# The reciprocal root of the query and key norms on GpSimd instead of VectorE

**Profiler page.** One profiled execution on the slowest core, in us unless ns is written; L12 is line 12 of the kernel. 1 busy time (PEld: TensorE's weight loads), 2 busy tenths in 40 slices (PEclk: granted clock), 3 DMA queues, 4 the chain that ended last, 5 costly groups with the idle time before them and its releaser, 6 DMA issues.

```text
span 884.1 us, 10982 instructions; the slowest of 8 cores (870.2 to 884.1 us)
## 1 busy us (share of the span) xinstructions
PE 752.6 (85%) x3882; PEld 316.2 (36%) x3882; DVE 526.2 (60%) x846; ACT 480.8 (54%) x1006; POOL 154.1 (17%) x172
## 2 busy tenths in 40 slices
PE   3697988786879887999879888878997989899988
PEld 2454544542345321334323213223333433333434
DVE  6556477769954568775454867676777463521201
ACT  1365444131545544676663545557774565889672
POOL 3102332023220022210002111231111002411000
PEclk9979996797999997999999969999999999999989
DMA  7955356500330200527514030635303020430000
GB/s 198 315 163 166 82 179 143 88 1 0 60 61 1 39 10 1 137 43 98 106 63 80 1 59 2 83 63 99 49 1 49 1 37 2 95 48 2 1 0 24
DMA packets 37085, 58.60 MB, mean 66 GB/s; under 512 B 6375, under 2 KB 25191, under 8 KB 35747
## 3 DMA queue, kind: packets, MB, share of 16 engines
q1 hardware_dynamic: 31798, 43.87, 25.2%
q0 software_dynamic: 2064, 10.88, 4.2%
q10 hardware_dynamic: 3168, 3.15, 1.1%
HBM read 46.03 MB, written 11.80 MB: 65 GB/s over the span
## 4 chain that ended last, share of the span: by engine, by line
PE 61%; DVE 20%; ACT 10%; issue 5%; DMA 4%; SPq 0%; POOL 0%; ACTq 0%; DVEq 0%
PE ps L772 13%; PE ps L760 11%; DVE maxima L1394 10%; PE ps L736 7%; PE ps L926 6%; PE ps L824 6%; ACT arena L1120 4%; PE ps L939 4%; DMA k_stage<-in_x 3%; PE ps L894 2%; PE ps L861 2%; PE ps L885 2%; PE ps L873 1%; PE ps L994 1%; PE ps L857 1%
## 5 line engine op out<-in xcount | busy, mean ns | idle before, releaser
L1394 DVE TENSOR_REDUCE maxima<-ps 128x2 f32<-128x1024 f32 x256 | 310.4, 1223 | 157.5 <-PE ps L736 156.8
L1120 ACT ACTIVATE arena<-ps 128x512 f32<-128x512 f32 x512 | 276.4, 599 | 182.4 <-PE ps L760 180.6
L760 PE MATMUL ps<-q_stage,k_stage 99*128 99x512 bf16 x512 | 165.4, 401 | 24.3 <-ACT arena L1120 13.9
L736 PE MATMUL ps<-k_max,q_max 64*128 64x512 bf16 x512 | 105.8, 412 | 47.5 <-DVE maxima L1394 37.3
L772 PE MATMUL ps<-arena,v_stage 128*32 128x512 f32 x1024 | 142.5, 630 | 0.0
L760 PEld LDWEIGHTS ps<-q_stage,k_stage 99*128 99x128 bf16 x512 | 35.6, 98 | 178.9 <-ACT arena L1120 93.7
L640 POOL TENSOR_TENSOR arena<-arena,tab 128x256 f32<-128x256 f32 x48 | 33.9, 735 | 321.8 <-issue 188.9
L824 PE MATMUL ps<-wqkv,xT 128*128 128x512 f32 x148 | 74.4, 628 | 7.1 <-issue 2.4
L736 PEld LDWEIGHTS ps<-k_max,q_max 64*128 64x128 bf16 x512 | 24.7, 94 | 144.6 <-DVE maxima L1394 90.8
L674 POOL TENSOR_TENSOR e_sb<-e_sb,rsum 128x512 f32<-128x512 f32 x38 | 39.4, 1038 | 171.0 <-DVE rsum L1486 171.0
L926 PE MATMUL ps<-e_sb,w 128*128 128x256 f32 (+3 forms) x240 | 60.3, 394 | 2.1 <-ACT e_sb L1176 2.1
(11 more groups left out here) (148 smaller groups left out, 748.8 us busy)
## 6 DMA issues: line engine op xcount, KB each, us to landing
k_stage<-k_parts SPq DMA_DIRECT2D x96, 128.0 KB, 5.3
k_parts<-k_stage SPq DMA_DIRECT2D x16, 384.0 KB, 4.0
k_max<-k_parts SPq DMA_DIRECT2D x48, 128.0 KB, 5.9
v_in<-v_tiles SPq DMA_DIRECT2D x16, 256.0 KB, 6.1
k_stage<-in_x ACTq DMA_DIRECT2D x6, 512.0 KB, 5.4
wqkv<-in_wqkv POOLq DMA_DIRECT2D x2, 1536.0 KB, 10.7
w<-in_w POOLq DMA_DIRECT2D x2, 1364.0 KB, 10.5
v_tiles<-v_in SPq DMA_DIRECT2D x4, 512.0 KB, 4.7
```

Of the source, the lines that this page charges most:

```text
L736: ins = mm(ps[:, bank + rg, :], q_max[r, hg % 2, hp, w * P:w * P + P], k_max[r, hp, ch * CQ:ch * CQ + CQ], start=True, stop=True)
L760: mm(ps[:, score_bank(hg, jt, h), :], k_stage[0:KALL, k % RING, h, at:at + P], q_stage[0:KALL, hg % 2, h, :], start=True, stop=True).then_ ...
L1120: nc.scalar.activation(probs[:, e % PROBS, :], ps[:, score_bank(hg, jt, h), :], ACT.Exp).then_inc(a_exp, 1)
L1394: v.tensor_reduce(maxima[:].rearrange("p (r x) c -> p r x c", r=2)[:, :, hp * QW + w, ch:ch + 1], ps[:, bank:bank + 2, :], AX.X, ALU.max). ...
```

**Starting point.**

- time, median of 3 runs: 884.52 us (884.28 to 885.44)
- profiled execution: 885.96 us, span of its slowest core 884.1 us
- TensorE busy: 752.6 us (85%)
- VectorE busy: 526.2 us (60%), 846 instructions
- ScalarE busy: 480.8 us (54%)
- GpSimd busy: 154.1 us (17%), 172 instructions
- chain that ended last: TensorE 61%, VectorE 20%, ScalarE 10%

**Computes.**

```python
xn = layernorm(x)                                   # x: 4096 x 256
y  = x + attn(xn) + ffn(xn)
# attn: 16 heads of 16, softmax over all 4096 keys, then an output projection
# ffn: two layers of local attention (8 heads of 64, windows of 128) and a gated MLP:
def layer(x, ...):
    qkv = shift_token(x) @ wqkv
    q, k, v = heads(qkv)
    q = q / clip(norm(q, axis=-1), 1e-12) * qs      # one norm for each token and head
    k = k / clip(norm(k, axis=-1), 1e-12) * ks
    q, k = rotary_xpos(q, k)
    x = x + local_attention(q, k, v) @ wo
    h = layernorm(shift_token(x)) @ w1 + b1
    return x + (a * gelu(g)) @ w2 + b2
```

**Modification.** The clamp of `ss` and its reciprocal root leave VectorE. GpSimd does them in five instructions: maximum with 1e-24, power -0.5 (a tensor of exponents is filled once), and one Newton step (square, times the sum, times -0.5 plus 1.5, times the root). They stand in GpSimd's stream behind the rotation of both windows. VectorE's scaling of the queries waits for them, its next sums of squares wait for the clamp. The scale factor of VectorE's version falls away, and the layer norms keep that version.

```diff
-        newton = sb("newton", [P, 2 * 2 * LH])
+        floored = sb("floored", [P, 2 * 2 * LH])
+        root = sb("root", [P, 2 * 2 * LH])
+        exponents = sb("exponents", [P, 2 * 2 * LH])
+        newton = sb("newton", [P, 4])
...
+            g.memset(exponents[:], -0.5)
...
-                pool.wait_ge(v_rn, 2 * t + 2)
+                pool.wait_ge(v_ss, WIN0[t + 1])
+                g.tensor_scalar(floored[:], ss[:], 1e-24, None, ALU.max).then_inc(g_floor, 1)
+                pool.wait_ge(g_floor, t + 1)
+                after(pool, v_q, ATT0[t])
+                g.tensor_tensor(rn[:], floored[:], exponents[:], ALU.pow).then_inc(g_root, 1)
+                pool.wait_ge(g_root, 4 * t + 1)
+                g.tensor_tensor(root[:], rn[:], rn[:], ALU.mult).then_inc(g_root, 1)
+                pool.wait_ge(g_root, 4 * t + 2)
+                g.tensor_tensor(root[:], root[:], floored[:], ALU.mult).then_inc(g_root, 1)
+                pool.wait_ge(g_root, 4 * t + 3)
+                g.tensor_scalar(root[:], root[:], -0.5, 1.5, ALU.mult, ALU.add).then_inc(g_root, 1)
+                pool.wait_ge(g_root, 4 * t + 4)
+                g.tensor_tensor(rn[:], rn[:], root[:], ALU.mult).then_inc(g_rn, 1)
+                pool.wait_ge(g_rn, t + 1)
...
-            def rsqrt(y, x, t, between=lambda step: None, done=None):
+            def rsqrt(y, x, t, between=lambda step: None):
 
                 nonlocal rsqrt_calls
-                last = RSQRT_STEPS if done is None else RSQRT_STEPS - 1
                 before, steps = rsqrt_calls, 0
-                rsqrt_calls += last
+                rsqrt_calls += RSQRT_STEPS
...
             def squares(t, i):
                 j = 0 if modes(t)[i] >= ATTN else 1
                 dve.wait_ge(a_sq, win(t, i) + 1)
+                after(dve, g_floor, t)
                 v.tensor_reduce(ss[:, (2 * i + j) * LH:(2 * i + 2) * LH], sq[:, j * INNER:].rearrange("p (h d) -> p h d", d=LD),
                                 AX.X, ALU.add).then_inc(v_ss, 1)
...
-            def norms(t, between):
-                dve.wait_ge(v_ss, WIN0[t + 1])
-                v.tensor_scalar(ss[:], ss[:], 1e-24, RSQRT_SCALE, ALU.max, ALU.mult).then_inc(v_rn, 1)
-                dve.wait_ge(v_rn, 2 * t + 1)
-                after(dve, g_qkr, WIN0[t])
-                rsqrt(rn[:], ss[:], newton[:], between, v_rn)
-
             def q_over_norms(t, i):
                 if modes(t)[i] < ATTN:
                     return
                 dve.wait_ge(v_add, win(t, i) + 1)
-                dve.wait_ge(v_rn, 2 * t + 2)
+                dve.wait_ge(g_rn, t + 1)
...
                 if quarter == 3:
-                    if r == 5:
-                        norms(t, between)
```

More of the change, by code:

```diff
@@ L405, in build @@
         v_outw, t_yT, a_yT, t_y, v_y = (sem(x) for x in ("v_outw", "t_yT", "a_yT", "t_y", "v_y"))
-        g_tab, g_rot, g_qkr, g_carry, g_res = (sem(x) for x in ("g_tab", "g_rot", "g_qkr", "g_carry", "g_res"))
+        g_tab, g_rot, g_floor, g_root, g_rn, g_qkr, g_carry, g_res = (
+            sem(x) for x in ("g_tab", "g_rot", "g_floor", "g_root", "g_rn", "g_qkr", "g_carry", "g_res"))
         v_zero, t_x, v_xTc, v_xT, t_qk, t_vv, a_qk, a_sq, a_v = (
             sem(x) for x in ("v_zero", "t_x", "v_xTc", "v_xT", "t_qk", "t_vv", "a_qk", "a_sq", "a_v"))
-        v_ss, v_rn, v_rsq, v_add, v_q, t_qkT, a_qkT = (
-            sem(x) for x in ("v_ss", "v_rn", "v_rsq", "v_add", "v_q", "t_qkT", "a_qkT"))
+        v_ss, v_rsq, v_add, v_q, t_qkT, a_qkT = (
+            sem(x) for x in ("v_ss", "v_rsq", "v_add", "v_q", "t_qkT", "a_qkT"))
         t_sc, v_nm, a_e, v_rsum, g_en, t_eT, a_eT, t_oT, a_oT = (
@@ L1330, in then @@
                     steps += 1
-                    if steps > last:
-                        ins.then_inc(done, 1)
-                        return
                     ins.then_inc(v_rsq, 1)
```

**After the run.** The edit cost 1.6% of the run time.

The changed kernel takes 900.92 us in the median of 4 runs (899.39 to 903.64), beside 884.59 us for the kernel before (884.28 to 885.44). The ratio is 1.0164, with a 95% interval of 1.0126 to 1.0201: slower by 14.5 us (0.0164 x 884.6). The profiled execution took 899.39 us, its slowest core spanned 897.6 us. Some medians further down also count an execution in which the cores of one die had a lower granted clock and took longer; the ratios leave it out and decide.

The account below looks back on a forecast made before the run. It took TensorE as 85% busy and paced by VectorE, whose reductions release the maxima products. Minus 15 us for the removed chains plus 6 given back made about minus 9: 875.5 us, range 868 to 886.

Parts of the forecast that it names:

- I estimate them at 2 to 3 us: Five small GpSimd instructions after the second window's rotation: 2 to 3 us, norms ready at about 345 instead of 342.85.
- the 1 or 2 us that VectorE would wait for them: VectorE, arriving up to 4 us earlier at its use of the norms, waits 1 or 2 us, reductions queued behind.
- 6 to 9 us: Given back by VectorE's waits for the norms, 1 to 2 us in each of six tiles, some absorbed in slack.
- The strongest way to a slower kernel: Power on GpSimd at 6 us or more: VectorE stands some 5 us per tile; about 892 us. Slower by over 0.2%: 0.20.
- 12 to 16 us: Gain from removing three or four chains among the first heads' maxima, at about 4 us of TensorE idle time each.
- three or four chains: Of seven norm chains, nine 32-element VectorE instructions each, those among the first heads' maxima; one took 5.75 us, delaying reductions.
- 1 or 2 us in the opening: Chains in the opening: removing them may shorten some wait by 1 or 2 us.
- the last stage: Stage without maxima, holding some of the other chains: nothing counted for their removal.

**Why the prediction was wrong.**

The forecast was about 9 us less (875.5 us); measured were 14.5 us more.

**Main cause.** The power instruction on GpSimd takes 5.46 us for 128x32 numbers, in each of the seven tiles, between the sums of squares and everything that needs the norms. With a multiplication in its place and nothing else changed, the kernel took 0.987 of the time before instead of 1.0164: the power is worth 26.0 us. With the power on half of the columns (2.94 us) the ratio was 1.0021, midway. Against this stands what the removal from VectorE brings, 25.7 us (with no root anywhere, ratio 0.9709; in that kernel nothing waits for norms either). Between that kernel and the one with the multiplication lie 14.2 us, for GpSimd's other small instructions and their late place. The three terms, -25.7 + 14.2 + 26.0, give +14.5 us by construction, as they are distances between the same four kernels; the intervals of the ratios leave each of them open by about 3 to 5 us.

**The step that failed** was the size of the term that was added: "I estimate them at 2 to 3 us" for the five instructions on GpSimd, and with it the 1 or 2 us that VectorE would wait for them. In the tile around 350 us they run from 348.49 to 355.61, 7.12 us; the power alone has 5.46 of it, the other four 0.22 to 0.29 us each and the gaps between them. No row of the kernel before showed such an instruction, and an operation that no row prices should have had its own wide bounds. Instead of 1 or 2 us VectorE waits 38.8 us in five tiles, and the "6 to 9 us" given back became 40.2 us (14.2 + 26.0).

**The way into slower was named.** The strongest way to a slower kernel was described as a slow power, with VectorE standing some 5 us before the scaling of the queries, maxima blocked behind it and the transposes of the last tile late, at about 892 us. This is what happened: VectorE stands 38.8 us in five tiles (slowest core), at most 12.07 at once. All slower outcomes together had a chance of 0.20, and the time named was 9 us short. It needed no 6 us for the power either; 5.46 were enough.

**What the removal is worth was also mis-sized.** The prediction counted 12 to 16 us by TensorE's idle time alone, 4 us for each of three or four chains, and 1 or 2 us in the opening. Without any root the kernel gained 25.7 us: by the stretches, the four tiles among the maxima became 21.4 us shorter, the one in the opening 2.6, the last one 0.0. In one of the four TensorE stood 4.33 us behind the chain, and the tile became 7.5 us shorter without it. Behind the stall the granted clock was 0.53 over 12 us, and eight value products of TensorE took 1.93 us in place of 1.06; without the stall it stayed at 1.00. The slow stretch was in the trace of the kernel before, and the prediction did not read it.

**Where the added work bites.** The prediction let the late norms reach the end through VectorE's queue. That way exists: with the keys scaled by a constant, and only the queries waiting, the ratio was 1.0176, though the norms came 1.0 us later in each tile there, which by estimate makes 5 to 6 of its 15.6 us. But with the queries scaled by a constant it was still 1.0122, as the transposes wait for the keys as well, 24.6 us in all on the slowest core. In the last stage, without maxima, the prediction counted nothing for the removal, and that held (19.7 us before and without a root). But for the added work it gave this tile no more than the others, 1 to 2 us, and it became the costliest: 28.2 us instead of 19.7, on the mean of the cores. VectorE waits 12.07 us there before the scaling of the queries, and TensorE 5.18 us before the transposes.

**What held.** The chain did lie on the path of the maxima. And in the tile with one attending window, where VectorE wants the norms 4.71 us after the power has ended, the removal paid: it became 4.9 us shorter, although its power took 5.47 us as well.

What stays open is how the 14.2 us divide. With the multiplication moved ahead of the second window's rotation the ratio was 0.9819 (0.9771 to 0.9867), against 0.987 (0.9826 to 0.9913) behind it; the times don't separate the two, and the stretches of the tiles give 4.7 us to the place. Some 3 us of VectorE's time are the query scaling, which behind the rotation starts together with GpSimd's scaling of the keys (eleven take 12.8 us, ahead of the rotation 9.9).

**What to carry to other kernels.**

Work that is moved off a queue must be priced on the engine that receives it, by the operation and not by the number of instructions; where no row has that operation, its price is the widest term of the forecast, and the engine's idle share (83% here) says nothing about the time to the first consumer. Look for the consumer that reads soonest after the result: here the slower producer was free only in the tile with one attending window, where the reader comes later still. And price a stall of TensorE with the matmuls at half clock that follow it, by windows over the granted clock on both sides.

**What was unexpected of the hardware.**

- On GpSimd a power on 128x32 numbers took 5463 ns and on 128x16 2937 ns: 158 ns for each column. A multiplication of the same 128x32 took 238 ns. The page "GPSIMD Engine Reference" of the Trainium skill (section "Elementwise — side-by-side cycle accounting") gives about 2.6 cycles for each element of a two-input `tensor_tensor`; at the 1.2 GHz in its "Specifications" that is an estimate of 1.11 us for 512 columns, and the trace agrees with 1.04. For each column the power takes about seventy times that (158 ns to 2.2).
- VectorE's steps on 32 columns, 0.19 us alone, took up to 1.19 us while GpSimd multiplied 128x512 numbers. The same page ("Specifications") names interfaces to SBUF that GpSimd shares with VectorE, with contention for a VectorE instruction with two inputs in SBUF, as the step of 1.19 us is; there the trace agrees. The addition of 128x1024 has two as well, and during a power, at 519.39, it took 1.22 us, as with GpSimd idle (1.21 at 359.47): here the measurement differs, the long instruction did not slow its neighbour.
- After a stall of 4 to 8 us the granted clock of TensorE was 0.53 to 0.54, for 12 us in the kernel before and for 6.5 us in the changed one.
